# Adding the output bias rows of two wide attentions on GpSimd instead of by a one-row product on TensorE

**Profiler page.** How to read it: one execution, slowest core, us unless ns; L and a number is a source line. 1 busy time by engine, 2 the same in 40 slices (tenths; PEclk the granted TensorE clock), 3 DMA queues, 4 the chain that set the end, 5 groups by cost and what they waited for, 6 DMA issues and landing times. The chain is left out here.

```text
span 7442.2 us, 183816 instructions
## 1 busy us (share of the span) xinstructions
PE 6354.9 (85%) x72876; PEld 4305.9 (58%) x72876; DVE 5310.5 (71%) x12933; ACT 3676.6 (49%) x7765; POOL 1879.9 (25%) x3750
## 2 busy tenths in 40 slices
PE   0886699999999999999576969899996989999692
PEld 0443466666666666665344745677774767777471
DVE  6787577777777777776998579677777768777642
ACT  1343255555555555555454442566663456666320
POOL 0221133333333333333233300000002651000147
PEclk9898799999999999999666789899997989999796
DMA  1000000000000000000000100000002320000232
GB/s 43 2 2 2 18 2 2 2 2 2 2 2 2 2 2 2 2 2 2 4 1 1 51 4 2 12 1 1 1 1 68 80 54 13 1 1 1 73 97 82
DMA packets 93110, 121.35 MB, mean 16 GB/s; under 512 B 16579, under 2 KB 61894, under 8 KB 91942
## 3 DMA queue, kind: packets, MB, share of 16 engines
q1 hardware_dynamic: 75014, 74.53, 3.2%
q0 software_dynamic: 17280, 35.42, 2.1%
HBM read 71.24 MB, written 38.80 MB: 15 GB/s over the span
## 5 line engine op out<-in xcount | busy, mean ns | idle before, releaser
L790 DVE TENSOR_REDUCE ga_max<-ps 128x8 f32<-128x1024 f32 (+1 forms) x1152 | 1348.0, 1212 | 267.2 <-PE ps L588 250.3
L733 ACT ACTIVATE nx_all<-ps 128x1024 f32<-128x1024 f32 (+1 forms) x1152 | 1123.7, 1021 | 608.0 <-PE ps L621 601.9
L809 DVE TENSOR_TENSOR ga_turned<-ps,cols 128x512 bf16<-128x512 bf16 x576 | 398.0, 691 | 554.6 <-PE ps L595 554.6
L588 PE MATMUL ps<-ga_k,nx_all 32*128 32x128 f32 (+1 forms) x18432 | 688.2, 286 | 23.1 <-issue 21.8
L610 PE MATMUL ps<-nx_all,ga_k 32*128 32x512 f32 (+1 forms) x4608 | 663.8, 646 | 3.3 <-DVE ga_max L790 3.3
L515 POOL TENSOR_TENSOR nx_all<-ga_q,cols 128x512 f32<-128x512 f32 x576 | 587.3, 1041 | 296.3 <-ACT ga_q L740 296.3
L727 ACT COPY ga_raw<-ps 128x256 f32<-128x256 f32 x576 | 214.6, 373 | 880.6 <-PE ps L650 878.4
L588 PEld LDWEIGHTS ps<-ga_k,nx_all 32*128 32x128 f32 x18432 | 581.6, 189 | 114.7 <-issue 68.3
L642 PE MATMUL ps<-nx_all,ga_v 128*18 128x128 f32 (+1 forms) x18432 | 630.5, 279 | 5.2 <-ACT nx_all L733 5.2
L1156 DVE TENSOR_REDUCE wa_sums<-wa_p 128x4 f32<-128x480 f32 x512 | 332.2, 649 | 353.9 <-ACT wa_p L1098 353.9
L1098 ACT ACTIVATE wa_p<-ps,wa_max 128x120 f32<-128x120 f32 x2048 | 547.4, 395 | 2.9 <-DVE wa_max L1148 2.7
(11 more groups left out here) (489 smaller groups left out, 13001.8 us busy)
## 6 DMA issues: line engine op xcount, KB each, us to landing
answered_in_order<-nx_all SPq DMA_DIRECT2D x39, 256.0 KB, 2.0
cv_h<-conv_rows SPq DMA_DIRECT2D x8, 1024.0 KB, 5.7
kept_rows<-nx_all SPq DMA_DIRECT2D x2, 4096.0 KB, 17.3
answered<-nx_all SPq DMA_DIRECT2D x32, 256.0 KB, 2.1
answered_early<-nx_all SPq DMA_DIRECT2D x28, 256.0 KB, 2.3
wa_w<-in_a_w SPq DMA_DIRECT2D x2, 2048.0 KB
nxT_all<-in_m_w SPq DMA_DIRECT2D x2, 2048.0 KB, 19.6
out<-x_all SPq DMA_DIRECT2D x8, 512.0 KB, 3.2
```

Source lines behind the costliest of these rows:

```text
L588: mm = pe.matmul(k.ps[:, SS + rg, j * nk:(j + 1) * nk], qm[rows, e % 2, j, t * P:(t + 1) * P], k_sb[rows, e % 2, t * nk:(t + 1) * nk], sta ...
L733: act.activation(pT[0:nk, s % 2, 8 * half:8 * half + 8, :].rearrange("p h n -> p (h n)"), k.ps[0:nk, at:at + 2, :].rearrange("p a n -> p ( ...
L790: dve.tensor_reduce(negmax[:, s % 2, 8 * half:8 * half + 8].rearrange("p (a h) -> p a h", a=2), k.ps[:, SS + 2 * half:SS + 2 * half + 2, 0 ...
L809: dve.tensor_tensor(turned[:, s % 2, :, :], bc(k.ps[:, SO, 256:320].bitcast(BF).unsqueeze(1), [P, 4, P]), bc(k.cols[:, 8:12].unsqueeze(2), ...
```

**Starting point.**

| What | Value |
|---|---|
| time, median of 3 runs | 7449.35 us |
| the profiled execution's own time | 7444.05 us |
| span of the profiled execution | 7442.2 us |
| mean granted TensorE clock | 0.921 of full speed |
| PE busy | 6354.9 us (85%) |
| DVE busy | 5310.5 us (71%) |
| ACT busy | 3676.6 us (49%) |
| POOL busy | 1879.9 us (25%) |
| POOL, multiply of 128x512 fp32 (line 515, another stage) | 1041 ns mean |
| POOL, copy of 96x480 fp32 (line 954) | 585 ns mean |

**Reference program.**

```python
def _L2_xattn_ref(x, context, Wq, Wk, Wv, Wo, bo):
    HEADS = 16
    DIM_HEAD = 64
    ...
    scores = jnp.einsum('bqhd,bkhd->bhqk', q, k) * scale
    attn = jax.nn.softmax(scores, axis=-1)
    out = jnp.einsum('bhqk,bkhd->bqhd', attn, v).reshape(B, Nq, h * dh)
    return out @ Wo + bo
...
x = x + jnp.tanh(g_xattn[2]) * _L2_xattn_ref(_layernorm(x, axis=-1), ctx_768, ...)
...
x = x + jnp.tanh(g_xattn[3]) * _L3_xattn_ref(_layernorm(x, axis=-1), ctx_768, ...)
```

**Patch.** The bias row is loaded into all 128 partitions and multiplied by the gate on POOL once for each attention. POOL then adds it to the four samples of each group, after the group's normalised rows have been staged. DVE's gated add waits for that. The product on PE is gone, and the first projection of a group opens the bank. A copy-like operation on a column (`carry`) goes ahead of each of POOL's adds.

```diff
-        orow = k.sb("wa_orow", [1, P], ctx=ctx)
+        orow = k.sb("wa_orow", [P, P], ctx=ctx)
+        carry = k.sb("wa_carry", [P, G + 1], ctx=ctx)
...
-                sp.dma_start(orow[:, :], weights["rows"][0:1, 1, :]).then_inc(loaded.sem, 16)
+                sp.dma_start(orow[:, :], weights["rows"][0, 1, :].partition_broadcast(P)).then_inc(loaded.sem, 16)
...
+                def add_row(g):
+                    pool.wait_ge(staged.sem, staged.upto(g + 1))
+                    pool.tensor_tensor(carry[:, g:g + 1], k.cols[:, 0:1], k.cols[:, 0:1], ALU.mult)
+                    x = k.x_all[:, TG * g:TG * (g + 1), :]
+                    pool.tensor_tensor(x, x, bc(orow[:, :].unsqueeze(1), [P, TG, P]), ALU.add).then_inc(shifted.sem, 1)
+
                 copy(0)
                 copy(1)
+                pool.wait_ge(loaded.sem, loaded.upto(2))
+                pool.tensor_tensor(carry[:, G:G + 1], k.cols[:, 0:1], k.cols[:, 0:1], ALU.mult)
+                pool.tensor_tensor(orow[:, :], orow[:, :], bc(gate_col, [P, P]), ALU.mult).then_inc(scaled_row.sem, 1)
+                pool.wait_ge(scaled_row.sem, scaled_row.upto(1))
                 if answered:
                     for stored, n in k.stored:
                         pool.wait_ge(stored.sem, n)
...
                 for g in range(2, G):
                     copy(g)
+                    add_row(g - 2)
                     if answered and g < 5:
                         for a in range(4 * g - 2, min(4 * g + 2, G)):
                             pick(a)
+                add_row(G - 2)
+                add_row(G - 1)
...
                     if e == 0:
                         pe.wait_ge(added.sem, added.upto(g))
-                        pe.matmul(k.ps[:, SY, :].rearrange("p (t c) -> p t c", c=P), k.ones[0:1, :],
-                                  bc(orow[0:1, :].unsqueeze(1), [1, TG, P]), start=True, stop=False)
                     for t in range(TG):
                         mm = pe.matmul(k.ps[:, SY, t * P:(t + 1) * P], oT[:, e % 2, t * P:(t + 1) * P], w[:, e, 3, :],
-                                       start=False, stop=e == E - 1 and t == TG - 1)
+                                       start=e == 0 and t == 0, stop=e == E - 1 and t == TG - 1)
...
                 def add(n):
                     dve.wait_ge(y_ps.sem, y_ps.upto(n + 1))
+                    dve.wait_ge(shifted.sem, shifted.upto(n // E + 1))
```

More of the change, by code:

```diff
@@ L941, in wide_attention @@
         added = k.sig("y_added", G)
+        scaled_row = k.sig("pool_step", 1)
+        shifted = k.sig("shifted", G)
         with nc.Block() as block:
```

**After the run.** New time over old: 0.997, so close to no change.

The changed kernel takes 7430.31 us (median of 8 runs, 7417.52 to 7437.99), the kernel before 7453.92 us (median of 8 runs, 7443.89 to 7465.99). The ratio is 0.997, with a 95% interval of 0.9959 to 0.9981: about 23 us or 0.3% faster, from 0.2% to 0.4%. The profiled execution took 7435.77 us, with a span of 7434.0 us and a mean granted clock of 0.919.

A forecast was written before the change was run, and what follows sets the result against it. The prediction took both wide attentions to be bound by PE. From 7449 us it took 30 for removed products, added 9 for late gathers and 1 for the wider row: 7429 us, range 7416 to 7446.

The forecast's parts named there:

- The gain of a product: Bias-row product on PE in both wide attentions: each removed saves 1.05 us, 32 x 1.05 = 33.6 us.
- 3 us taken off: Second attention, some four groups while gathering: PE busy only 7.29 of 10 us, so 3 us less gain.
- GpSimd's adds cost nothing: 32 adds of 128x512 on nearly idle POOL, about 1.04 us each, released early; DVE has slack: 0 us.
- The late gathers: Second attention's start: gathers wait for the load and row scaling, 8.2 + 0.5, so all starts about 9 us later.
- The bias row in 128 partitions: Load of each attention: the wide row may land later than one row, about 0.5 us in each.
- The sum: Whole kernel: 7449 - 30 + 9 + 1 = 7429 us.
- The likeliest case: Whole kernel: time within 0.3% of before, chance 0.51, against 0.42 for faster and 0.07 for slower.

**Why the prediction was right on the time, and where its terms were off.**

**The main cause.** The kernel got about 23 us faster because 32 one-row products are gone from TensorE, which is the full engine in both wide attentions (395 of 400 us busy at full granted clock, before and after). A group of four samples took 56.33 us with the product and takes 55.28 us without it: 1.05 us each, 33.6 us for 32. With the products taken out and nothing put in, the two attentions of the profiled execution were 36.0 us shorter (19.2 and 16.8); the same kernel in timed runs was at 0.9965 of before (0.9953 to 0.9977). About a third of the gain is given back, most of it by one wait: GpSimd now waits for the load of the weights and the bias row before it issues the gathers that the second attention starts with. That wait alone, as one line in the kernel before, made the second attention 7.2 us longer.

**The gain of a product, forecast 1.05 us from the distance of two PE starts.** Right: the period of the steady groups fell by exactly that. In the trace of the kernel before, the two matmuls that make up a product last 0.64 us each on average, 1.28 together, and overlap their neighbours; the distance of starts in a full stream is the price, not the durations.

**3 us taken off because PE is not full while gathering.** This step failed: with the product taken out alone, the second attention gained 16.8 us, the same 16 x 1.05 as steady groups give. The stretch in which it joins gathered rows, up to the fifth gated add, became 7.3 us shorter for five products, not less than their 5.3. A window in which PE is busy 7.29 of 10 us did not mean that the product lay in the idle part. That its place on PE was ahead of work that others waited for is the likely reason; no run isolates it.

**GpSimd's adds cost nothing, forecast 0.** Right in the steady groups: with four adds instead of one in each group (5.76 us of GpSimd) they still took 55.27 us. In the changed kernel the one add of a steady group falls beside VectorE's two searches for maxima, which read PSUM and take 1.22 us as before the change:

```profile
5326.02 1.22 DVE L1162 TENSOR_REDUCE wa_max<-ps 128x4 f32<-128x480 f32 x2 [0.44 <-PE ps L1038]
5325.64 1.27 POOL L973 TENSOR_TENSOR x_all<-x_all,wa_orow 128x512 f32<-128x512 f32 x1
```

Wrong while the second attention gathers. There VectorE adds gathered rows to the same tensor with instructions that read two SBUF operands, and three blocks of them fell together with an add and took 2.43, 2.90 and 2.36 us instead of 1.13, which is 4.3 us of VectorE. The one of 2.90 also met GpSimd's copy of a context block. The kernel before has that copy too, and with only the wait added such a block took 1.49 us, so some 0.4 of the 4.3 us is not the add's. First a block of the kernel before, then two of the changed kernel, with the POOL adds beside them:

```profile
6116.91 1.13 DVE L1176 SCALAR_TENSOR_TENSOR x_all<-nx_all,share,x_all 128x128 f32<-128x128 f32 x4
```

```profile
6119.35 2.43 DVE L1191 SCALAR_TENSOR_TENSOR x_all<-nx_all,share,x_all 128x128 f32<-128x128 f32 x4
6119.51 1.26 POOL L973 TENSOR_TENSOR x_all<-x_all,wa_orow 128x512 f32<-128x512 f32 x1
...
6241.94 2.36 DVE L1191 SCALAR_TENSOR_TENSOR x_all<-nx_all,share,x_all 128x128 f32<-128x128 f32 x4
6242.10 1.26 POOL L973 TENSOR_TENSOR x_all<-x_all,wa_orow 128x512 f32<-128x512 f32 x1
```

What reached the end is 1 to 4 us. In the changed kernel's second attention 1.2 us remain when 16.8 and 7.2 are accounted for (-8.4 measured). Two comparisons with and without the adds gave 3.7 and 3.8 us: without the product and with early gathers (940.24 against 936.53 us), and with the product and late gathers (964.37 against 960.58). Of these, 1.4 and 1.0 us lie ahead of PE's first turn of normalised rows, before any add runs. An add was also longer than forecast, 1.27 us instead of 1.04. The Trainium skill, "SBUF — State Buffer", section "Who interferes with whom", says that a VectorE instruction with two SBUF inputs contends with a GpSimd instruction that reads SBUF. The trace agrees: the two blocks shown took 1.30 and 1.23 us longer, each beside an add of 1.26.

**The late gathers, forecast 9 us.** The mechanism was right and the size too large: the first gather started 8.0 us later, PE's first turn of normalised rows 6.4 us later, and the wait alone cost 7.2 us. The 1.6 us between 8.0 and 6.4 are ScalarE's: before, its table load of 1.28 us and its copies lay between VectorE's statistics and the square root; with the rows later, they are done while everything waits. Putting the gathers ahead of the wait took 4.7 us off the second attention, 6.2 up to its fifteenth group.

**The bias row in 128 partitions, forecast 0.5 us in each attention.** No row gave this term. In the first attention PE's first matmul came 8.97 us after the load was issued instead of 8.41; over all kernels run it was 8.83 to 8.97 us with the wide row and 8.41 to 8.91 with one row, about 0.3 us apart in the mean. In the second it came 9.38 us after the load instead of 10.49, but 9.38 to 10.49 with the wide row and 9.77 to 11.36 with one row over all kernels. So these runs show no cost of it in the second attention.

**The sum.** Forecast: -30 + 9 + 1 = -20 us. By the runs: -33.6, +7.2, 1 to 4 for the adds and about 0.3 for the load: -22 to -25. The measured 0.3% (0.2 to 0.4%) agrees with both, since the misses partly cancelled: a gain 3.6 us larger and a wait 2 us smaller against adds that were not free. That 7429 us lies within 2 us of the measured 7430.31 is luck besides: the forecast started from the 7449.35 us of three runs, and the median of eight runs of the same kernel is 7453.92. The likeliest case was put just inside 0.3%, and the median lies at that bound; the measurement cannot tell the sides.

**What stays open.** What is given back is read from one profiled execution of each kernel. The timed runs do not separate the changed kernel (7430.31 us, 0.9959 to 0.9981 of before) from the one with the products out and nothing put in (7428.16 us, 0.9953 to 0.9977). They do show a cost of what was added: with everything added and the product kept the kernel took 1.0003 to 1.0023 of the time before, and with the wait alone 1.0002 to 1.0021. Identical first attentions differed by 2 to 3 us: 944.35 us before the change and 941.90 with only the wait added, 930.17 after the change and 927.27 with the gathers first. Between 40 and 250 us into the first attention some windows show a granted clock between 0.91 and 0.98 in one kernel and 1.00 in the other, and so do the last 10 us (0.75 before the change, 1.00 with the products out). That fits differences of this size, but no run isolates it.

**What to carry to other kernels.**

Where one engine's list is full, price an instruction on it by the change of the period of the loop, or by the distance to the next start, and not by its duration. That price holds for the stream it was read in: alone a one-row product held TensorE for 1.05 us, and four added behind it held it for 0.86 us each and slowed what came after. When a helper engine gets new work, look at what its list did before at that place: here a wait at its head, for a row that is first used 78 us into the first attention and 86 us into the second, stood ahead of gathers on which the whole stage waited. Place such waits behind the work that others wait for.

**What the runs showed of the hardware that was not expected.**

The granted TensorE clock fell although PE was busy without a gap. With five one-row products in a row (ten matmuls of 1x512 with one row of weights, 4.5 us) the windows show 1.00, then 0.77, 0.50 and, behind full-height matmuls, 0.95 again. The kernel before with four products added for each of its 32 took 185 us more: 1.44 us for an added product, where it held PE for 0.86. The Trainium skill, "TensorE: Matmul & The Clock Gate", section "What's actually happening", says that the clock follows how busy the PE has been recently and is either 1.2 or 2.4 GHz. The two levels agree with this trace. Busy as this profile counts it was not enough to keep 2.4 GHz: in the windows with 0.77 and 0.50, PE is shown busy for all of the time.
